# Memory attention on one Trainium2 core: the weighted sum of gathered rows moved from VectorE to TensorE

## Chip, cores and metric

The kernel runs on 1 core of one Trainium2 chip. The metric is the device time of one launch in microseconds (us), as the median of several runs.

## What is computed

The whole program is four graph layers, each followed by a feed-forward layer, on a state `x` of 2048 tokens by 128 features. The change lies in the last layer only, a product-key memory whose picked keys and values are used in a causal attention with 8 heads:

```python
q = (x @ Wq).reshape(b, n, HEADS, DIM) * DIM ** (-0.5)
kv_scores, indices = _pk(x, Wq_pk, pk_keys)          # 16 weights (a softmax) and 16 row numbers per token and head
ind = indices + offsets[None, None, :, None]
k = jnp.einsum('bnhk,bnhkd->bnhd', kv_scores, keys_table[ind])
v = jnp.einsum('bnhk,bnhkd->bnhd', kv_scores, values_table[ind])
sim = jnp.einsum('bihd,bjhd->bhij', q, k)             # masked to the causal half, softmax, times v, then @ Wo
```

`_pk` takes the 16 best of 128 scores on each of two sides, forms the 256 sums, and takes the 16 best of these. The two `einsum`s over `k` are what the change touches: each token's key and value are a sum of 16 table rows, each times its own weight. Everything is float32.

## The kernel before

The tokens are cut into 16 tiles of 128, so there are 8 heads times 16 tiles, 128 tiles in all. In the code `c` counts the 32 tiles of two heads (`ROUND`), `r` runs over the four pairs of heads in a hardware loop on each engine, and `t` is the tile's place within its head. Tile `t` attends to tiles 0 to `t`, so its attention grows with `t` from one block of 128 columns to sixteen. All engines run their own list of instructions, written out by hand, and meet through semaphores.

For one tile the steps are:

- TensorE `sim` (L1766) multiplies the tile with the key map, and ScalarE `copy_sims` (L1833) takes the 256 scores to SBUF.
- VectorE `topk` (L1914 to L1977) finds the 16 best pairs and writes their row numbers to `row_i`; ScalarE `softmax16` (L1837) and VectorE `weights` (L1983, L1986) make the 16 weights `w16`.
- GpSimd (L1757) issues 16 indirect DMAs for the tile, each of which brings one row of 256 numbers (key and value side by side) to each of the 128 partitions. It waits for the row numbers (`idx_ready`) and for one of four slots of `rows` to be free (`ws_done`). Four gathers share one semaphore of `rows_in`.
- VectorE `add_pick` (L1905 once, L1908 fifteen times) multiplies each gathered 128x256 block by its weight and adds it up in `kv`. The last of the 16 frees the slot.
- TensorE transposes the key half of `kv` (L1786), ScalarE copies it to `kT` (L1849), and TensorE computes the scores of the tile against all keys so far into PSUM banks 0 to 3 (L1773).
- VectorE `row_max` (L1991 to L2002), ScalarE `exponentials` (L1844, L1845), TensorE transposes of the probabilities (L1798) with ScalarE copies (L1856), the product with the values (L1803), its copy (L1859), the output matrix (L1806), and VectorE `add_out` (L2009 to L2017).

The steps of several tiles are interleaved. In its step `c` VectorE runs `topk` of tile `c+3`, `weights` of `c+2`, `row_max` of `c-2` and `add_out` of `c-3`, and the sixteen picks of tile `c` are placed one at a time between the dependent instructions of those, in fixed order; so `row_max(c-2)` stands behind picks that wait for rows of tile `c`. TensorE's step `c` is: wait for the exponentials of `c-2` (`exd`), keys and scores of `c-1`, `sim` of `c+5`, output of `c-2`. ScalarE's step is `softmax16(c+3)`, `exponentials(c-2)`, `copy_keys(c-1)`, `copy_sims(c+5)`, `output(c-2)`. At the second tile of each head TensorE also computes the 2048 queries of the head (L1780), and ScalarE copies them (L1874).

Of the kernel before, what the change touches and what calls it, by code (L numbers as in the profile page):

```python
# [21 lines left out]
def build(nc, io, upto=99):  # L22

    with ExitStack() as ctx:
# [1604 lines left out]
        with ExitStack() as p0:  # L1629
            SLOTS = 4  # L1630
            half_w = sb("half_w", [DK, H8 * 2, P], scope=p0)
            half_k = sb("half_k", [DK, H8 * 2, KEYS], scope=p0)
# [3 lines left out]
            qT, kT, prob = (ring[:, k, :] for k in range(3))  # L1636
# [16 lines left out]
            kv = sb("kv", [P, 2, NT, 2 * P], scope=p0)  # L1653

            with ExitStack() as s1, nc.Block() as block:
# [28 lines left out]
                @block.vector  # L1684
                def _(dve):

                    dve.memset(qT[:, :], 0.0)
                    dve.memset(kT[:, :], 0.0)
                    dve.memset(oT[:, :], 0.0)
                    dve.memset(wo[:, 0, :], 0.0)  # L1690
                    dve.memset(r2[:, :, :], 1.0)
                    dve.wait_ge(c_set, 2)
                    dve.tensor_copy(iota16[:, :], iota16_i[:, :])

            with ExitStack() as s2, nc.Block() as block:
# [17 lines left out]
                w16 = sb("w16", [P, SLOTS, TOP], scope=s2)  # L1713
                row_i = sb("row_i", [P, SLOTS, TOP], I32, s2)
# [5 lines left out]
                         "kt_mm", "kt_cp", "s_mm", "mx", "exd", "tr_mm", "pt_cp", "pv", "o_cp", "y_mm", "y_acc", "dstep", "act_step")  # L1720
# [29 lines left out]
                def _(pool):  # L1750
                    with pool.Fori(0, H8) as h:
                        for t in range(NT):
# [3 lines left out]
                            for k in range(TOP):  # L1756
                                pool.indirect_dma_start(rows[:, t % SLOTS, k, :], None, io["tables"],  # L1757
                                                        bass.IndirectOffsetOnAxis(ap=row_i[:, t % SLOTS, k:k + 1], axis=0)).then_inc(rows_in[t % SLOTS][k // 4], 16)

                @block.tensor  # L1760
                def _(pe):
# [7 lines left out]
                    def scores(c):  # L1769
                        t = c % NT  # L1770
# [10 lines left out]

                    def keys_and_scores(r, c):
                        _, half, t = place(c)
                        pe.wait_ge(S["ws_done"], r * ROUND + c + SLOTS + 1)
                        pe.wait_ge(S["sim_cp"], r * ROUND + c + 7)
                        pe.transpose(bank[4][:, 2 * KEYS:2 * KEYS + P], kv[:, half, t, 0:P], ident[:, :]).then_inc(S["kt_mm"], 1)  # L1786
                        pe.wait_ge(S["kt_cp"], r * ROUND + c + 2)
                        if t == 0:
                            pe.wait_ge(S["q_cp"], r * 8 + c // NT * 4 + 4)
                        scores(c)  # L1790
# [19 lines left out]
                    scores(-2)  # L1810
# [3 lines left out]
                    with pe.Fori(0, H8 // 2) as r:  # L1814
                        for c in range(ROUND):
# [7 lines left out]
                    keys_and_scores(H8 // 2, -1)  # L1823
# [5 lines left out]
                def _(act):  # L1829
# [17 lines left out]
                    def copy_keys(r, c):  # L1847
                        act.wait_ge(S["kt_mm"], r * ROUND + c + 2)
                        act.copy(tile(kT, c % NT), bank[4][:, 2 * KEYS:2 * KEYS + P]).then_inc(S["kt_cp"], 1)  # L1849
# [13 lines left out]
                    for n in range(5):  # L1863
                        copy_sims(0, n)
                        if n >= 2:
                            softmax16(0, n - 2)
                    with act.Fori(0, H8 // 2) as r:
# [11 lines left out]
                    copy_keys(H8 // 2, -1)  # L1879
# [5 lines left out]
                def _(dve):  # L1885
                    K = {"n": 0, "sum": 0}
# [11 lines left out]
                    def add_pick(r, c, k):  # L1898

                        _, half, t = place(c)  # L1900
                        row, w, acc = rows[:, t % SLOTS, k, :], w16[:, t % SLOTS, k:k + 1], kv[:, half, t, :]
                        if k % 4 == 0:
                            dve.wait_ge(rows_in[t % SLOTS][k // 4], r * (ROUND // SLOTS * 64) + (c // SLOTS + 1) * 64)
                        if k == 0:
                            K["sum"] = done(dve.tensor_scalar(acc, row, w, None, ALU.mult))  # L1905
                            return
                        after(K["sum"])
                        ins = dve.scalar_tensor_tensor(out=acc, in0=row, scalar=w, in1=acc, op0=ALU.mult, op1=ALU.add)  # L1908
                        if k < TOP - 1:
                            K["sum"] = done(ins)  # L1910
                        else:
                            ins.then_inc(S["ws_done"], 1)

                    def topk(r, c, pick):  # L1914

                        slot, b = c % SLOTS, best[:, c % 2, :]
# [33 lines left out]
                        pick(0)  # L1950
# [3 lines left out]
                        pick(1)  # L1954
# [178 lines left out]
```

## Time and profile before

| | |
|---|---|
| runs | 4136.85 us median of 3 (4135.53 to 4141.35) |
| profiled execution | span 4154.9 us from its first to its last instruction; the page gives no other time of it |
| VectorE busy | 2707.5 us (65%) |
| TensorE busy | 2308.5 us (56%), mean granted clock 0.744 |
| GpSimd busy | 2155.3 us (52%) |
| ScalarE busy | 838.8 us (20%) |
| DMA | 402.46 MB, mean 97 GB/s |

The profiled execution lies 18 us above the median. The last layer takes the span from about 1444 us to the end. Busy shares are averages over layers of very different kinds, so what bounds the last layer is read in that stretch alone. In the rows below, GpSimd is POOL, VectorE is DVE, ScalarE is ACT, TensorE is PE for matmuls and PEld for weight loads. A float32 matmul shows as two MATMUL records, a transpose as one.

### The profile page before, as it was taken

The page shows a single profiled execution, that of the slowest core. Times are in us where ns is not written, and L with a number is a line of the kernel's source. Part 1 is how long each engine was busy: PE and PEld are TensorE (multiplying, and loading weights), DVE is VectorE, ACT ScalarE, POOL GpSimd, SP SyncE. Part 2 cuts the span into 40 slices and gives each one's busy share as a digit, 9 for nine tenths or more (in the row PEclk, how much of TensorE's full clock was granted, in tenths as well). Part 3 has the DMA queues.
Part 4 walks back from the last instruction along what each step waited for, and adds up shares of the span by engine and source line. Part 5 has one row for each costly group of instructions (what it writes and reads, how often), then busy time and mean ns, then how long its engine had stood idle before and what let it go on. Part 6 is the DMA issues. An engine that isn't in the chain of part 4 may idle for free. (4 is left out here: it accounts for less than half of the span.)

```text
span 4154.9 us, 38701 instructions
## 1 busy us (share of the span) xinstructions
PE 2308.5 (56%) x8603; PEld 1352.1 (33%) x8604; DVE 2707.5 (65%) x9650; ACT 838.8 (20%) x2176; POOL 2155.3 (52%) x2268
## 2 busy tenths in 40 slices
PE   8799469487799833453462453354344345345345
PEld 3333244236446422332231232232232223123124
DVE  7655332547324287777777777777777777777775
ACT  0265110010023111221121121121122122112112
POOL 0000110113200077777777777777777777777773
PEclk9899778659898966775775675676576577677567
DMA  4220114015431433333333333333333333333332
GB/s 150 85 81 31 47 54 165 9 38 165 125 129 42 137 97 102 103 102 102 102 103 102 101 103 103 103 104 102 101 102 103 102 103 104 102 103 102 103 102 62
DMA packets 179884, 402.46 MB, mean 97 GB/s; under 512 B 43707, under 2 KB 92867, under 8 KB 170948
## 3 DMA queue, kind: packets, MB, share of 16 engines
q0 software_dynamic: 103424, 279.19, 23.6%
q1 hardware_dynamic: 62404, 114.47, 8.1%
q10 hardware_dynamic: 13824, 6.30, 0.5%
q8 instruction: 74, 1.21, 0.1%
q14 instruction: 158, 1.29, 0.1%
HBM read 392.84 MB, written 6.95 MB: 96 GB/s over the span
## 5 line engine op out<-in xcount | busy, mean ns | idle before, releaser
L1757 POOL DMA_INDIRECT table_rows<-in_tables,row_i x2048 | 2020.0, 986 | 639.3 <-issue 623.1
L1908 DVE SCALAR_TENSOR_TENSOR kv<-table_rows,w,kv 128x256 f32<-128x256 f32 x1920 | 920.1, 479 | 604.8 <-DMA table_rows<-in_tables,row_i 604.5
L1786 PE MATMUL psum<-ident,kv 128*128 128x128 f32 x129 | 58.0, 449 | 1269.8 <-ACT ring L1845 1269.8
L1773 PE MATMUL psum<-ring 128*128 128x512 f32 (+3 forms) x656 | 471.0, 875 | 49.5 <-ACT ring L1849 49.5
L1786 PEld LDWEIGHTS psum<-ident,kv 128*128 128x128 f32 x129 | 22.8, 177 | 1297.0 <-issue 1205.4
L1803 PE MATMUL psum<-ring,kv 128*128 128x128 f32 x2238 | 298.0, 289 | 88.3 <-ACT ring L1856 75.3
L1844 ACT ACTIVATE ring<-psum,neg_m 128x1792 f32<-128x1792 f32 (+14 forms) x122 | 137.4, 1126 | 1023.9 <-DVE neg_m L2000 1023.7
L1803 PEld LDWEIGHTS psum<-ring,kv 128*128 128x128 f32 x2238 | 271.2, 198 | 124.9 <-ACT ring L1856 113.4
L1773 PEld LDWEIGHTS psum<-ring 128*128 128x128 f32 x656 | 183.8, 303 | 278.9 <-issue 190.3
L772 POOL MEMSET zero<- 128x2560 f32 x1 | 2.2, 2232 | 467.5 <-POOLq L155 467.5
L635 PE MATMUL psum<-a_pos,G_pos 128*128 128x512 f32 x384 | 183.0, 613 | 19.0 <-DVE m_neg L568 19.0
L1798 PE MATMUL psum<-ident,ring 128*128 128x128 f32 x1119 | 177.0, 297 | 17.3 <-ACT ring L1856 15.6
L1856 ACT COPY ring<-psum 128x512 f32<-128x512 f32 (+2 forms) x328 | 158.4, 526 | 38.4 <-PE psum L1798 31.3
L1798 PEld LDWEIGHTS psum<-ident,ring 128*128 128x128 f32 x1119 | 145.9, 154 | 58.0 <-ACT ring L1856 31.2
L1833 ACT COPY sims<-psum 128x256 f32<-128x256 f32 x133 | 49.6, 373 | 570.1 <-PE psum L1766 558.0
L1993 DVE TENSOR_REDUCE m<-psum 128x1 f32<-128x1792 f32 (+14 forms) x122 | 149.9, 1229 | 0.0
L1359 POOL DMA_DIRECT2D node_w<-in_fff_w x96 | 51.6, 538 | 176.7 <-PE psum L1403 95.3
L1383 DVE SCALAR_TENSOR_TENSOR picked_tok<-node,nrel,scaled 128x128 f32 x384 | 109.4, 347 | 47.5 <-PE psum L1403 29.0
L1403 PE MATMUL psum<-picked_tok,node_w 128*128 128x128 f32 x768 | 112.4, 292 | 42.9 <-DMA node_w<-in_fff_w 39.8
L1675 POOL MEMSET yacc<- 128x2048 f32 x1 | 1.8, 1806 | 225.0 <-POOLq L155 225.0
L1403 PEld LDWEIGHTS psum<-picked_tok,node_w 128*128 128x128 f32 x768 | 95.4, 196 | 60.6 <-issue 60.6
L1766 PE MATMUL psum<-key_map,hT 128*128 (+1 forms) x266 | 105.8, 488 | 9.4 <-ACT sims L1833 9.4
(532 smaller groups left out, 4393.2 us busy)
## 6 DMA issues: line engine op xcount, KB each, us to landing
ring<-in_adjT SPq DMA_DIRECT2D x80, 1024.0 KB, 4.9
table_rows<-in_tables,row_i POOLq DMA_INDIRECT x2048, 2.8
node_w<-in_fff_w SPq DMA_DIRECT2D x192, 64.0 KB, 2.1
node_w<-in_fff_w ACTq DMA_DIRECT2D x96, 64.0 KB, 2.0
node_w<-in_fff_w POOLq DMA_DIRECT2D x96, 64.0 KB, 2.3
ew<-in_moe_w SPq DMA_DIRECT2D x8, 514.0 KB, 3.9
l_ew<-in_l_ew SPq DMA_DIRECT2D x1, 1536.0 KB
h_scat<-zero SPq DMA_DIRECT2D x1, 1280.0 KB, 5.3
```

Source lines behind the costliest of these rows:

```text
L635: pe.matmul(bank[b + k][:, :], G[h][:, s, k * P:(k + 1) * P], a_part[h][:, s, :], start=first, stop=last)
L1383: ins = dve.scalar_tensor_tensor(out=picked[:, k, :], in0=node[:, :, :].rearrange("p l t -> p (l t)")[:, bass.ds(x[u], P)], scalar=nrel[:, ...
L1403: ins = pe.matmul(psum[:, bass.ds(o[u], P)], wt[:, k, :], picked[:, k, :], start=False, stop=False, skip_group_check=True)
L1757: pool.indirect_dma_start(rows[:, t % SLOTS, k, :], None, io["tables"], bass.IndirectOffsetOnAxis(ap=row_i[:, t % SLOTS, k:k + 1], axis=0) ...
L1766: pe.matmul(bank[4][:, 0:2 * KEYS], tile(hT, t), key_map[:, bass.ds(r * 2 + head, 1), :].rearrange("p a k -> p (a k)"), start=True, stop=T ...
L1773: ins = pe.matmul(bank[b][:, 0:w], tile(qT, t), kT[:, b * CW:b * CW + w], start=True, stop=True)
L1798: ins = pe.transpose(bank[5 + (banks_before(t) + b) % 2][:, (j % 4) * P:(j % 4 + 1) * P], tile(prob, j), ident[:, :])
L1803: ins = pe.matmul(bank[7][:, P:2 * P], kv[:, half, j, P:2 * P], probT[:, j, :], start=(j == 0), stop=(j == t))
L1844: act.activation(prob[:, 0:t * P], psum[:, 0:t * P], ACT.Exp, bias=neg_m[:, 0:1], accum_out=r2[:, c % 2, 0:1])
L1856: act.copy(probT[:, 4 * b:4 * b + w, :].rearrange("p t d -> p (t d)"), bank[5 + (banks_before(t) + b) % 2][:, 0:w * P]).then_inc(S["pt_cp" ...
L1908: ins = dve.scalar_tensor_tensor(out=acc, in0=row, scalar=w, in1=acc, op0=ALU.mult, op1=ALU.add)
L1993: dve.tensor_reduce(m2[:, 0:1], psum[:, 0:t * P], AX, ALU.max)
```

## The change

TensorE now forms the weighted sum. ScalarE builds for each of the 16 picks a 128x128 matrix that has the tile's weights on its diagonal (`spread_weights`, the identity times a column of `w16`), two tiles deep in the new tensor `diag`. TensorE's `combine` does two accumulating matmuls per pick into bank 4: one with the key half of the gathered rows as weights and the diagonal matrix as moving operand, which gives the keys transposed, and one with the diagonal matrix as weights and the value half as moving operand. ScalarE's `copy_kv` takes both halves to `kv` in one copy; the separate transpose and `kT` are gone, and the scores read the transposed keys from `kv`. The 16 picks leave VectorE's list, whose order becomes `row_max`, `add_out`, `topk`, `weights`. `w16` and `row_i` get eight slots in place of four. `half_w` and `half_k` move into `ring`, and the clearing of `kT` goes.

```diff
-            half_w = sb("half_w", [DK, H8 * 2, P], scope=p0)
-            half_k = sb("half_k", [DK, H8 * 2, KEYS], scope=p0)
+            half_w = ring[0:DK, 2, :].rearrange("p (k d) -> p k d", d=P)
+            half_k = ring[0:DK, 3, :].rearrange("p (k d) -> p k d", d=KEYS)
...
+            diag = sb("pick_diag", [P, 2, TOP, P], scope=p0)
...
-                    dve.memset(kT[:, :], 0.0)
...
-                w16 = sb("w16", [P, SLOTS, TOP], scope=s2)
-                row_i = sb("row_i", [P, SLOTS, TOP], I32, s2)
+                w16 = sb("w16", [P, 2 * SLOTS, TOP], scope=s2)
+                row_i = sb("row_i", [P, 2 * SLOTS, TOP], I32, s2)
...
+                    def scores(r, c):
+                        _, half, t = place(c)
+                        pe.wait_ge(S["kv_cp"], r * ROUND + c + 2)
+                        if t == 0:
+                            pe.wait_ge(S["q_cp"], r * 8 + c // NT * 4 + 4)
                         for b in range(banks_of(t)):
-                            w = min(CW, (t + 1) * P - b * CW)
-                            ins = pe.matmul(bank[b][:, 0:w], tile(qT, t), kT[:, b * CW:b * CW + w], start=True, stop=True)
+                            w = min(4, t + 1 - 4 * b)
+                            ins = pe.matmul(bank[b][:, 0:w * P].rearrange("p (t d) -> p t d", d=P), tile(qT, t),
+                                            kv[:, half, 4 * b:4 * b + w, 0:P], start=True, stop=True)
                         ins.then_inc(S["s_mm"], 1)
+
+                    def combine(r, c):
+
+                        slot = c % SLOTS
+                        pe.wait_ge(S["diag_set"], r * ROUND + c + 1)
+                        pe.wait_ge(S["sim_cp"], r * ROUND + c + 7)
+                        for k in range(TOP):
+                            if k % 4 == 0:
+                                pe.wait_ge(rows_in[slot][k // 4], r * (ROUND // SLOTS * 64) + (c // SLOTS + 1) * 64)
+                            pe.matmul(bank[4][:, 2 * KEYS:2 * KEYS + P], rows[:, slot, k, 0:P], diag[:, c % 2, k, :],
+                                      start=(k == 0), stop=(k == TOP - 1))
+                            ins = pe.matmul(bank[4][:, 2 * KEYS + P:2 * KEYS + 2 * P], diag[:, c % 2, k, :], rows[:, slot, k, P:2 * P],
+                                            start=False, stop=(k == TOP - 1), skip_group_check=True)
+                        ins.then_inc(S["ws_done"], 1)
...
-                        pe.transpose(bank[4][:, 2 * KEYS:2 * KEYS + P], kv[:, half, t, 0:P], ident[:, :]).then_inc(S["kt_mm"], 1)
-                        pe.wait_ge(S["kt_cp"], r * ROUND + c + 2)
...
+                    pe.matmul(bank[4][:, 2 * KEYS:2 * KEYS + 2 * P], tile(qT, 0), qT[:, 0:2 * P], start=True, stop=True).then_inc(S["ws_done"], SLOTS)
+                    pe.wait_ge(S["ws_done"], SLOTS)
...
-                            keys_and_scores(r, c - 1)
+                            scores(r, c - 1)
                             sim(r, c + 5)
                             output(r, c - 2)
+                            combine(r, c)
...
+                    def copy_kv(r, c):
+                        _, half, t = place(c)
+                        act.wait_ge(S["ws_done"], r * ROUND + c + SLOTS + 1)
+                        act.copy(kv[:, half, t, :], bank[4][:, 2 * KEYS:2 * KEYS + 2 * P]).then_inc(S["kv_cp"], 1)
+
+                    def spread_weights(r, c, ks):
+
+                        act.wait_ge(S["w_set"], r * ROUND + c + 1)
+                        for k in ks:
+                            ins = act.mul(diag[:, c % 2, k, :], ident[:, :], w16[:, c % (2 * SLOTS), k:k + 1])
+                        if k == TOP - 1:
+                            ins.then_inc(S["diag_set"], 1)
...
                         for c in range(ROUND):
-                            softmax16(r, c + 3)
                             exponentials(r, c - 2)
+                            copy_kv(r, c - 1)
...
-                            copy_keys(r, c - 1)
                             copy_sims(r, c + 5)
+                            spread_weights(r, c + 1, range(0, TOP // 2))
                             output(r, c - 2)
+                            spread_weights(r, c + 1, range(TOP // 2, TOP))
+                            softmax16(r, c + 3)
...
-                        return done(dve.tensor_scalar(w16[:, c % SLOTS, :], e16[:, c % 2, :], e, None, ALU.mult))
+                        dve.tensor_scalar(w16[:, c % (2 * SLOTS), :], e16[:, c % 2, :], e, None, ALU.mult).then_inc(S["w_set"], 1)
...
                         for c in range(ROUND):
-                            def pick(k):
-                                add_pick(r, c, k)
-                            topk(r, c + 3, pick)
-                            pick(7)
-                            weights(r, c + 2, pick)
-                            pick(9)
-                            row_max(r, c - 2, pick)
-                            pick(12)
-                            add_out(r, c - 3, pick)
-                            pick(15)
+                            row_max(r, c - 2)
+                            add_out(r, c - 3)
+                            dve.wait_ge(S["ws_done"], r * ROUND + c + 1)
+                            topk(r, c + 3)
+                            weights(r, c + 2)
```

## Rows read from the trace of the kernel before

**Rows 1.** The page: span, busy times, GpSimd's share in 40 slices.

```profile
span 4154.9 us, 38701 instructions
PE 2308.5 (56%) x8603; PEld 1352.1 (33%) x8604; DVE 2707.5 (65%) x9650; ACT 838.8 (20%) x2176; POOL 2155.3 (52%) x2268
...
POOL 0000110113200077777777777777777777777773
```

**Rows 2.** View of line 1757: durations in ns, waits before it, waits for it.

```profile
L1757 POOL DMA_INDIRECT table_rows<-in_tables,row_i x2048: 945/949/1269, 1458.3 to 4101.4; - x187
...
  issue: 623.1, 2044
  DVE row_i L1977: 15.9, 3
...
  DVE kv L1908: 604.5, 363
...
DMA to landing us min/median/max: 2.7/2.8/4.5
```

**Rows 3.** Stretches: us, busy us (instructions) of PE, PEld, DVE, ACT, POOL; clock.

```profile
1458.25:1478.70 20.45, 1.22 (x2) 0.50 (x2) 19.59 (x99) 1.55 (x6) 15.59 (x16) 0.50 0.35 97
...
1500.20:1521.00 20.80, 15.16 (x95) 11.54 (x95) 19.27 (x72) 9.54 (x24) 15.95 (x16) 1.00 0.36 105
...
sum 2697.00, PE 1171.56 PEld 745.34 DVE 2035.55 ACT 534.76 POOL 2020.03; mean PE 146.44 PEld 93.17 DVE 254.44 ACT 66.85 POOL 252.50
```

**Rows 4.** Timeline, 3010 to 3019 us: start us, us, instruction, idle before it.

```profile
3010.77 0.95 POOL L1757 DMA_INDIRECT table_rows<-in_tables,row_i  x1 [0.30 <-issue]
3010.80 0.48 DVE L1908 SCALAR_TENSOR_TENSOR kv<-table_rows,w,kv 128x256 f32<-128x256 f32 x1
...
3017.04 1.23 POOL L1757 DMA_INDIRECT table_rows<-in_tables,row_i  x1 [0.30 <-issue]
3017.34 0.17 DVE L1957 TENSOR_SCALAR ij_i<-best_i 128x16 uint32<-128x16 uint32 x1
```

**Rows 5.** Groups by line, 1500 to 4100 us: count, busy us, mean ns, idle before.

```profile
L1908 DVE SCALAR_TENSOR_TENSOR kv<-table_rows,w,kv 128x256 f32<-128x256 f32 x1894 | 907.7, 479 | 604.0 <-DMA table_rows<-in_tables,row_i 603.8
...
L1905 DVE TENSOR_SCALAR kv<-table_rows,w 128x256 f32<-128x256 f32 x126 | 53.5, 424 | 0.0
...
L1833 ACT COPY sims<-psum 128x256 f32<-128x256 f32 x126 | 47.0, 373 | 537.7 <-PE psum L1766 537.7
...
L1849 ACT COPY ring<-psum 128x128 f32<-128x128 f32 x126 | 33.5, 266 | 73.5 <-PE psum L1786 73.5
```

**Rows 6.** Timeline of TensorE at two head starts, and around tiles of low clock.

```profile
1507.62 3.69 PE L1780 MATMUL psum<-hT,wq 128*128 128x512 f32 x8 [2.28 <-ACT ring L1845]
...
1514.27 1.14 PE L1798 MATMUL psum<-ident,ring 128*128 128x128 f32 x8 [0.24 <-ACT ring L1856]
1516.09 3.84 PE L1803 MATMUL psum<-ring,kv 128*128 128x128 f32 x32 [0.68 <-ACT ring L1856]
...
2163.88 5.87 PE L1780 MATMUL psum<-hT,wq 128*128 128x512 f32 x8 [4.04 <-ACT ring L1845]
...
2247.39 1.06 PE L1766 MATMUL psum<-key_map,hT 128*128 x2
...
2249.98 2.08 PE L1803 MATMUL psum<-ring,kv 128*128 128x128 f32 x8 [0.68 <-ACT ring L1856]
```

**Rows 7.** One short stretch around those tiles, columns as in group 3.

```profile
2240.00:2250.00 10.00, 4.70 (x12) 2.69 (x12) 7.86 (x34) 2.28 (x7) 7.56 (x9) 0.50 0.34 101
```

**Rows 8.** Waits of all engines: us in total, times, longest.

```profile
PE psum L1786 <- ACT ring L1845: 1269.8, 121, 29.2
```

**Rows 9.** Timeline of the end.

```profile
4101.41 0.95 POOL L1757 DMA_INDIRECT table_rows<-in_tables,row_i  x1 [0.30 <-issue]
...
4121.46 0.27 ACT L1849 COPY ring<-psum 128x128 f32<-128x128 f32 x1 [0.56 <-PE psum L1786]
4121.77 6.54 PE L1773 MATMUL psum<-ring 128*128 128x512 f32 x8 [0.36 <-ACT ring L1849]
```

More of the change, by code:

```diff
@@ L1635, in build @@
             wo = sb("wo", [P, H8 + 1, P], scope=p0)
-            qT, kT, prob = (ring[:, k, :] for k in range(3))
+            qT, prob = ring[:, 0, :], ring[:, 2, :]
             probT = ring[:, 3, :].rearrange("p (t d) -> p t d", t=NT)
@@ L1809, in _ @@
                     pe.matmul(bank[7][:, 2 * P:3 * P], oT[:, :], wo[:, 0, :], start=True, stop=True).then_inc(S["y_mm"], 1)
-                    scores(-2)
+                    for b in range(banks_of(NT - 2)):
+                        w = min(CW, (NT - 1) * P - b * CW)
+                        ins = pe.matmul(bank[b][:, 0:w], tile(qT, 0), qT[:, 0:w], start=True, stop=True)
+                    ins.then_inc(S["s_mm"], 1)
+                    pe.matmul(bank[4][:, 2 * KEYS:2 * KEYS + 2 * P], tile(qT, 0), qT[:, 0:2 * P], start=True, stop=True).then_inc(S["ws_done"], SLOTS)
+                    pe.wait_ge(S["ws_done"], SLOTS)
                     pe.sem_inc(S["q_mm"], 4)
@@ L1866, in _ @@
                             softmax16(0, n - 2)
+                    spread_weights(0, 0, range(TOP))
                     with act.Fori(0, H8 // 2) as r:
                         for c in range(ROUND):
-                            softmax16(r, c + 3)
                             exponentials(r, c - 2)
+                            copy_kv(r, c - 1)
                             if c % NT == 1:
@@ L1885, in _ @@
                 def _(dve):
-                    K = {"n": 0, "sum": 0}
+                    K = {"n": 0}
                     def done(ins):
@@ L1896, in after, with topk @@
                         dve.wait_ge(S["dstep"], step_no)
[L1898 to L1916, printed above, removed]
+                    def topk(r, c):
+                        slot, b = c % (2 * SLOTS), best[:, c % 2, :]
                         v = [sims[:, c % 2, p * KEYS:(p + 1) * KEYS] for p in range(2)]
@@ L1949, in topk @@
                         second = done(dve.max(b[:, 8:16], pair_rest[:, :]))
-                        pick(0)
                         after(second)
@@ L1967, in topk @@
                         marked = done(ins)
-                        pick(4)
                         hv = hot[:, :, :, :].rearrange("p k s i -> p k (s i)")
@@ L1983, in weights, with row_max @@
                         inverted = done(dve.reciprocal(e, e))
-                        pick(8)
                         after(inverted)
-                        return done(dve.tensor_scalar(w16[:, c % SLOTS, :], e16[:, c % 2, :], e, None, ALU.mult))
-                    def row_max(r, c, pick):
+                        dve.tensor_scalar(w16[:, c % (2 * SLOTS), :], e16[:, c % 2, :], e, None, ALU.mult).then_inc(S["w_set"], 1)
+                    def row_max(r, c):
                         t = c % NT
@@ L2003, in row_max, with add_out @@
                         ins.then_inc(S["mx"], 1)
-                    def add_out(r, c, pick):
+                    def add_out(r, c):
                         t, q = c % NT, r2[:, c % 2, :]
@@ L2018, in add_out @@
                                                  op0=ALU.mult, op1=ALU.add).then_inc(S["y_acc"], 1)
-                    def no_pick(k):
-                        pass
                     dve.sem_inc(S["sim_read"], 2)
-                    dve.sem_inc(S["ws_done"], SLOTS)
                     after(done(dve.memset(head_base[:, :], -float(KEYS * KEYS))))
                     for n in range(3):
-                        topk(0, n, no_pick)
+                        topk(0, n)
                         if n < 2:
-                            after(weights(0, n, no_pick))
+                            weights(0, n)
                     with dve.Fori(0, H8 // 2) as r:
```

41 lines of the change are left out of this document (10 added, 31 removed).

## The prediction

> **What bounds the kernel now.** I read the page first. VectorE is the busiest engine over the whole span, but from slice 15 on GpSimd stands at a flat 7 tenths [rows 1], and a flat line in a stage whose work per tile grows from one block to sixteen means that this engine sets the pace. So the second view is that of its one line, the gathers: 2048 of them from 1458.3 to 4101.4 us, in 2643.1 us, or 1.291 us from start to start, 20.65 us a tile. GpSimd's waits for another engine come to 16 us, nearly all before the first gather; the rest of its idle time is 0.305 us of "issue" after each one (623.1 us over 2044) [rows 2]. It is never held up, by row numbers or by slots. What waits is VectorE, 604.5 us for rows to land [rows 2]. VectorE was busy 2035.6 us of these 2697 [rows 3], but the picks are work that waits for GpSimd. ScalarE (535) and TensorE (1172) have more room still [rows 3]. The change takes work from an engine that isn't the bound. Outside the gathers' 2643 us it can only touch what lies before 1458 us and after 4101 us.
>
> **What the gathers cost at the least.** A gather's median is 949 ns and its mean 986 ns (2020.0 us over 2048 on the sum row) [rows 2, 3]. At 949 plus 305 ns the same 2047 steps take 2567 us, so 76 us, 0.60 us a tile, are an excess of some gathers over the rest. The timeline shows where it arises: a gather beside picks alone takes 0.95 us, one with a short TENSOR_SCALAR in its first third (L1957) takes 1.23 us [rows 4]. In steps 1 and 2 of the prologue VectorE runs `topk` and `weights` of two tiles without picks between them, beside 16 gathers: these take 20.45 us with 15.59 us busy, or 25 ns over the median each, 0.4 us for two passes of top-k. A full step takes 20.80 with 15.95 busy, 0.74 over 16 x 1.254 = 20.06 us [rows 3].
>
> **Part by part.**
> VectorE loses 16 picks a tile: 1920 x 0.479 + 128 x 0.424 = 974 us [rows 5], of 2036. It keeps about 8.3 us a tile against a pace of 20.65. On the path this is worth nothing by itself, as VectorE's idle time grows by as much.
>
> What it may be worth is the excess. The instructions that a slow gather lies beside all stay; but without picks they stand together, in some 5 us of top-k instead of spread over ten, and touch fewer gathers. Bounds: nothing is left of the excess (-76 us), or the short instructions, which now fall at any phase of a gather, hit one more gather a tile at the dearest price in the rows (1.23 - 0.95 = 0.28 us, +36 us). The nearest row is the prologue with its 0.2 us a pass; `row_max` and `add_out` come on top, say 0.1 to 0.15. I take 0.35 us a tile in place of 0.60: -0.25 x 128 = -32, rounded to -30 us.
> The Trainium skill (GPSIMD Engine Reference, Key points) says that GpSimd shares its SBUF interfaces with VectorE and contends with instructions in a two-port mode or with two SBUF inputs. A pick has two SBUF inputs, and yet the gather beside it has its median length [rows 4], so here the trace speaks for the short instructions and against the picks; by the page the removal of 1920 of them would give back more than I take.
>
> TensorE gains 32 matmuls of 128 columns a tile, 64 records, and loses one transpose (0.47 us). The nearest rows are those of L1803, the same shape with a weight load each: 3.84 us for 32 records, 0.12 each, in one place, and 2.08 for 8, up to 0.26 each, in another [rows 6]. The first lies in a stretch with granted clock 1.00, the 2.4 GHz level [rows 3], the second at the end of one with 0.50, the 1.2 GHz level [rows 7]. So `combine` takes 7.7 us or 14 to 16.6 us. A whole step of TensorE for an average tile (8.5 blocks) at the high level: scores by the four 512-column matmuls of 3.69 us, 0.23 a block, 8.5 x 0.23 = 2.0; `sim` 0.6; transposes 8.5 x 0.14 = 1.2; values 17 x 0.12 = 2.0; output 0.5, two records and their drain; `combine` 7.7; 14.0 us of work. Waits inside the step: for `copy_kv` a hop of 0.36 [rows 9] and 0.37 = 0.75 (the copy of 128x256 from PSUM costs the 373 ns of L1833 against 266 of L1849 [rows 5]); for the probabilities' copies 0.7 [rows 6]; for `oT` one more hop, 0.35; and a new one: ScalarE does eight `spread_weights` between `copy_sims` and the first of those copies. No row has that form; bounds are 0.2 and 0.4 us each, I take 0.3 by L1849's 0.27, so 2.4 us, of which transposes cover 0.5 to 1: 1.7 us. Sum 17.5 us a tile, under 20.65. At the low level the work doubles nearly: 27 + 3.5 = 30 us, over it. The head's queries add 3.7 to 5.9 us once in 16 tiles [rows 6].
> Which level holds? TensorE now idles 10.5 us on average before a tile (1269.8 us in 121) [rows 8] and starts low. After 2.28 us of idle between tiles the queries still ran at the high level (3.69 us), after 4.04 us not (5.87) [rows 6]. In the changed kernel either TensorE keeps up, then it may run low while it waits for rows; or it falls behind, then it is dense, its waits are under 2.5 us, and it rises to the high level, at which it catches up. So its mean pace is GpSimd's. Four slots let GpSimd run three tiles (60 us) ahead of `combine`; heads' ends (t = 12 to 15, 20 to 23 us a step) cost a lag of some 5 us that the buffer takes. Worth on the path: 0.
>
> The new waits. TensorE's `combine(c)` waits for the diagonals, the sims and four times for rows; queued behind it are the scores of `c`, the output of `c-1` and `sim` of `c+6`. Who waits for them is ScalarE and VectorE, for steps that lead to the row numbers of tile `c+4`, 60 us before GpSimd wants them. ScalarE's `copy_kv` waits for `combine`, with `copy_sims`, `spread_weights` and the output's copies behind it; its load rises by 16 x 0.3 = 4.8 us a tile to about 9. VectorE's wait for `ws_done` is on a step three tiles back. `topk` now stands behind `row_max` and `add_out`, so behind TensorE, with the same 60 us of slack. Slots of `w16`, `row_i` and the moved `half_w`, `half_k` cost nothing; the cleared `kT` lay beside GpSimd's longer memsets. All this is hidden by the slots: if that cover goes, each tile costs TensorE's step.
>
> Before the first gather TensorE does one more matmul of 256 columns and a wait on itself: by L1766's 1.06 us [rows 6], +1 us (0.6 to 1.5).
>
> The end. The last gather starts at 4101.41 and the span ends 53.5 us later [rows 1, 9]. In between VectorE's `row_max` was held behind picks waiting for rows, so that TensorE had two tiles of scores to do after the last rows; the scores of the last tile started only at 4121.77, after the copy at 4121.46, and then ran low, 6.54 us [rows 9]. From that copy to the end are 33.4 us. In the changed kernel `row_max(30)` and its exponentials are done while the last rows come. The last rows land 2.8 us after the last start [rows 2], eight matmuls of `combine` take 1.9, TensorE's lag at the end of a head adds 4 to 6: at 8.7 to 10.7 us `ws_done` is up, 0.4 us later the copy starts, and from it 33.5 us run as before, less 3 because TensorE has just been dense (3.69 us in place of 6.54 for 2048 columns [rows 6, 9]). Sum 39.6 to 41.6 against 53.5: -12 to -14. Ends: no lag and all of it, -18; a lag of a whole step at the low level, -2. I take -12.
>
> **Sum.** -30 - 12 + 1 = -41 us: 4154.9 becomes 4114 on the profiled execution; the median of the runs lies 18 us lower, so 4096.
>
> **Rivals.**
> (A) The gathers stay as slow as they are: the excess follows the instructions' number, which is all but the same. Then -12 + 1: 4126. For it: no row proves that a pick-free pass costs less in the steady state.
> (B) The excess grows by up to 36 us with only the end's gain: 4130 to 4162. For it: the short instructions were locked to the landing of rows and now fall at any phase.
> (C) TensorE becomes the bound. Mechanism: waits inside its step (1.7 us behind `spread_weights`, 0.7, 0.75, and those for rows) keep it at the low level, so a step costs 30 us at worst. With a share f of its work at the high level the step is 17.5 f + 30 (1 - f); it passes 20.65 us when f falls under 0.75. At one half it is 23.8, +3.1 x 128 = +400 us: 4530. For it: the granted clock of the stage is between 0.5 and 1.0 now [rows 3, 7], and steps with small t run low throughout [rows 6]. Against it: idle of 2.28 us did not lower it, and a TensorE that lags has no longer ones.
> The Trainium skill (TensorE: Matmul & The Clock Gate, HAM oscillation) says that matmul bursts between waits for data fall back to the low clock each time. That is the mechanism of (C), and the trace agrees for today's tiles, which start low after their 10.5 us.
> (D) The change does not do what it says for the time: gathers as before and the end given back by TensorE's lag: 4135 to 4140.
>
> **Chances.** Forecast 0.60, A 0.15, B 0.08, C 0.12, D 0.05. About 0.2% (8 us) is what a measurement of this kernel can tell from no change. Faster: the forecast nearly always, and most of A, 0.74; within 0.2%: the rest of A, and D, 0.11; slower: B, C, 0.15. The range runs from 4060 (excess nearly gone, best end) to 4140 (well into B); C and the upper part of B are left out.
>
> **What would show it.** Right: L1757's line still without waits on row numbers or slots, its mean between 949 and 986 ns, last start 20 to 45 us earlier; VectorE's waits gone from DMA to TensorE; `combine`'s records at 0.12 us where dense; 38 to 44 us from the last start to the end. Wrong: GpSimd waiting for `ws_done` (C), L1757's mean at or over 986 ns (A, B), an end longer than 48 us (D).

## The result and the profile after

The changed kernel takes 4074.3 us (median of 4, 4073.2 to 4077.0); the kernel before, in the runs beside it, 4138.3 us. The ratio is 0.9848, with a 95% interval of 0.9835 to 0.9861: 64 us faster, where 41 were forecast. The time lies in the forecast's range (4060 to 4140), but the largest term of the sum had the wrong mechanism and less than half its size.

The page after, the same lines as in [rows 1]:

```profile
span 4073.1 us, 54565 instructions
PE 3145.0 (77%) x16668; PEld 2339.2 (57%) x16669; DVE 2012.5 (49%) x7601; ACT 1423.1 (35%) x4240; POOL 2083.9 (51%) x2268
...
POOL 0000110023300057777777777777777777777774
...
L1757 POOL DMA_INDIRECT table_rows<-in_tables,row_i x2048 | 1948.8, 952 | 639.6 <-issue 616.5
```

VectorE lost 695 us of busy time (the forecast's 974 was a sum of durations, which counts time twice where neighbouring instructions overlap) and TensorE gained 837. GpSimd's flat line is still there; the view below shows that it ends earlier. The view of line 1757, against [rows 2]:

```profile
L1757 POOL DMA_INDIRECT table_rows<-in_tables,row_i x2048: 942/946/1247, 1458.8 to 4030.2; - x187
...
  issue: 616.5, 2024
  DVE row_i L1980: 18.6, 9
  PE psum L1790: 4.6, 15
...
  PEld psum L1788: 91.2, 56
  PE psum L1788: 80.2, 50
```

GpSimd waits for a slot 4.6 us in all, so it is still the bound. The gathers go from 1458.8 to 4030.2: 2571.4 us against 2643.1, or 72 us less, nearly the whole excess of 76 that the forecast had worked out. The mean is 952 ns against 986; the median moved by 3 ns only. The rest by the spans: the start is 0.5 us later, and from the last gather's start to the end are 4073.1 - 4030.2 = 42.9 us against 53.5, or -10.6. The sum is -81.8 us between the two profiled executions.

TensorE during one late step, and at the start of the last tile:

```profile
4020.23 3.46 PE L1776 MATMUL psum<-kv,ring 128*128 128x512 f32 x8 [0.55 <-ACT kv L1864]
4023.53 0.59 PE L1766 MATMUL psum<-key_map,hT 128*128 x2
4023.96 1.04 PE L1806 MATMUL psum<-ident,ring 128*128 128x128 f32 x8
4027.39 0.92 PE L1806 MATMUL psum<-ident,ring 128*128 128x128 f32 x6 [2.40 <-ACT ring L1879]
4029.00 6.28 PE L1811 MATMUL psum<-ring,kv 128*128 128x128 f32 x28 [0.69 <-ACT ring L1879]
4035.63 0.49 PE L1814 MATMUL psum<-wo,attn_oT 128*128 x2 [0.36 <-ACT attn_oT L1882]
...
4043.30 0.37 ACT L1864 COPY kv<-psum 128x256 f32<-128x256 f32 x1 [2.98 <-PE psum L1790]
```

The wait of 2.40 us is the one behind eight `spread_weights`; the product with the values after it takes 0.22 us a record, the low level of the clock, where [rows 6] has 0.12. The weighted sum itself runs from 4035.96 to 4043.1, 64 records at 0.11.

### The profile page after: what moved, and what is told of

It is laid out like the page before. It is cut to its first block and busy times, and to the rows that moved or that the text cites. A ratio compares the mean times of both kernels' runs of the same rounds, so it can differ in the third digit from the quotient of the medians.

```text
span 4073.1 us, 54565 instructions
## 1 busy us (share of the span) xinstructions
PE 3145.0 (77%) x16668; PEld 2339.2 (57%) x16669; DVE 2012.5 (49%) x7601; ACT 1423.1 (35%) x4240; POOL 2083.9 (51%) x2268
## 5 line engine op out<-in xcount | busy, mean ns | idle before, releaser
L1757 POOL DMA_INDIRECT table_rows<-in_tables,row_i x2048 | 1948.8, 952 | 639.6 <-issue 616.5
L1788 PE MATMUL psum<-pick_diag,table_rows 128*128 128x128 f32 x4096 | 841.5, 289 | 80.6 <-DMA table_rows<-in_tables,row_i 80.2
L1790 PE MATMUL psum<-table_rows,pick_diag 128*128 128x128 f32 x4096 | 831.2, 286 | 0.0
L1788 PEld LDWEIGHTS psum<-pick_diag,table_rows 128*128 128x128 f32 x4096 | 666.1, 204 | 91.5 <-DMA table_rows<-in_tables,row_i 91.2
L1790 PEld LDWEIGHTS psum<-table_rows,pick_diag 128*128 128x128 f32 x4096 | 662.2, 203 | 0.0
L1870 ACT ACTIVATE pick_diag<-ident,w 128x128 f32<-128x128 f32 x2064 | 630.3, 390 | 0.0
L1811 PE MATMUL psum<-ring,kv 128*128 128x128 f32 x2238 | 412.2, 361 | 220.5 <-ACT ring L1879 220.5
L1811 PEld LDWEIGHTS psum<-ring,kv 128*128 128x128 f32 x2238 | 382.2, 267 | 254.3 <-ACT ring L1879 254.3
L1776 PE MATMUL psum<-kv,ring 128*128 128x512 f32 (+3 forms) x648 | 286.1, 575 | 94.1 <-ACT kv L1864 82.2
L1776 PEld LDWEIGHTS psum<-kv,ring 128*128 128x128 f32 x648 | 119.0, 200 | 224.1 <-issue 193.9
L1403 PE MATMUL psum<-picked_tok,node_w 128*128 128x128 f32 x768 | 112.6, 292 | 42.9 <-DMA node_w<-in_fff_w 36.9
```

Source lines behind the costliest of these rows:

```text
L1403: ins = pe.matmul(psum[:, bass.ds(o[u], P)], wt[:, k, :], picked[:, k, :], start=False, stop=False, skip_group_check=True)
L1776: ins = pe.matmul(bank[b][:, 0:w * P].rearrange("p (t d) -> p t d", d=P), tile(qT, t), kv[:, half, 4 * b:4 * b + w, 0:P], start=True, stop ...
L1788: pe.matmul(bank[4][:, 2 * KEYS:2 * KEYS + P], rows[:, slot, k, 0:P], diag[:, c % 2, k, :], start=(k == 0), stop=(k == TOP - 1))
L1790: ins = pe.matmul(bank[4][:, 2 * KEYS + P:2 * KEYS + 2 * P], diag[:, c % 2, k, :], rows[:, slot, k, P:2 * P], start=False, stop=(k == TOP ...
L1811: ins = pe.matmul(bank[7][:, P:2 * P], kv[:, half, j, P:2 * P], probT[:, j, :], start=(j == 0), stop=(j == t))
L1870: ins = act.mul(diag[:, c % 2, k, :], ident[:, :], w16[:, c % (2 * SLOTS), k:k + 1])
```

## Experiments

**Is the kernel before as its first profile shows it?** The same kernel, profiled again.

> The kernel before, profiled once more. Its first profiled execution had a span of 4154.9 us where the other runs of it lay near 4138, and its gathers took 2643 us from first to last start. Theory P (that execution was a long one in the gather stage): a span near 4137 us here with the gathers in about 2625 us, a mean of 977 ns or so. Theory Q (the 18 us lie elsewhere, or every profiled execution has them): gathers again in 2643 us, mean 986 ns.

It had a span of 4149.5 us (4152.1 us of device time), again above the 13 other runs beside it (median 4138.7, all between 4131.5 and 4146.2).

```profile
L1757 POOL DMA_INDIRECT table_rows<-in_tables,row_i x2048: 942/949/1265, 1459.1 to 4098.3; - x187
```

Gathers in 2639.2 us, the end in 51.2. So theory Q: the picture of the gathers holds, 4 us apart, but the spans of both profiled executions of this kernel lie 11 to 18 us over its median. The changed kernel's does not (4075.1 among 4073.2 to 4077.0). That is why the difference of the spans is 82 us and that of the medians 64. What makes this difference of 18 us is open.

**What slowed the gathers?** Four kernels give VectorE 16 useless instructions per step, in a spare tile that nobody reads, on top of the changed kernel. The first puts them between the dependent instructions, where the picks had been:

```diff
+                    def load(r, c, k):
...
+                        ins = dve.scalar_tensor_tensor(out=idle_out[:, :], in0=xT[:, 0:2 * P], scalar=eps[:, 0:1], in1=xT[:, 2 * P:4 * P], op0=ALU.mult, op1=ALU.add)
```

> The changed kernel with 16 extra SCALAR_TENSOR_TENSOR of 128x256 float32 per step on VectorE, two SBUF inputs each, placed between the dependent instructions as the picks were; they read xT and write a spare tile, and wait for no gathered rows. Theory 1, as in the prediction (slow gathers come from the short instructions, and there are fewer slow ones where these stand close together): most of the 72 us come back, gather mean 970 to 986 ns, about 4125 us. Theory 2 (a gather is only slowed where an instruction with two SBUF inputs stands next to a short one): the same here, 4110 to 4145 us. Theory 3 (VectorE's waits for landed rows locked the phases, the picks as such do nothing): gathers stay near 952 ns, 4074 to 4085 us.

The second has another instruction in the same places:

```diff
-                        ins = dve.scalar_tensor_tensor(...)
+                        ins = dve.max(idle_out[:, 0:8], xT[:, 0:2 * P])
```

> As the run before, but each extra instruction is a MAX8 over 256 float32 of SBUF, nearly as long (about 0.42 us) with a single SBUF input. Theory 1 (spreading the short instructions out is what costs): the same as with the picks, gather mean 970 to 986 ns, about 4125 us. Theory 2 (it takes two SBUF inputs next to a short instruction): gathers stay near 952 ns, 4074 to 4085 us.

The third has the first's instructions, all 16 behind `weights`:

```diff
                             weights(r, c + 2)
+                            for k in range(TOP):
+                                load(r, c, k)
```

> The changed kernel with the same 16 extra SCALAR_TENSOR_TENSOR, all in one block at the end of VectorE's step, so that the short instructions stand as close together as in the changed kernel. Theory 1: gathers near 952 ns, 4074 to 4085 us. Theory 2: nearly the same, as only one short instruction stands next to a pick, 952 to 956 ns. A fourth theory, the rule that two SBUF inputs contend with GpSimd by themselves: gather mean well over 970 ns, 4120 us or more.

The fourth has a single SBUF input, the form of L1905, in the first's places:

```diff
-                        ins = dve.scalar_tensor_tensor(...)
+                        ins = dve.tensor_scalar(idle_out[:, :], xT[:, 0:2 * P], eps[:, 0:1], None, ALU.mult)
```

> The changed kernel with 16 extra TENSOR_SCALAR of 128x256 float32 between the dependent instructions of VectorE's step, one SBUF input each, the form of the first pick (331 ns at the least). If only instructions with two SBUF inputs slow a gather: as with the extra MAX8, 4074 to 4085 us, gather mean 952 to 957 ns. If short instructions of this kind (the prediction's reading) or those that read one tensor through both ports slow it too: gather mean 965 ns or more, 4100 us or more.

The gathers' line in the page of each, count, busy us and mean ns; first with the picks mixed in:

```profile
L1758 POOL DMA_INDIRECT table_rows<-in_tables,row_i x2048 | 2016.6, 985 | 639.7 <-issue 614.1
```

with MAX8 mixed in:

```profile
L1758 POOL DMA_INDIRECT table_rows<-in_tables,row_i x2048 | 1956.9, 956 | 640.2 <-issue 619.5
```

with the picks in a block:

```profile
L1758 POOL DMA_INDIRECT table_rows<-in_tables,row_i x2048 | 1998.5, 976 | 639.6 <-issue 618.0
```

with TENSOR_SCALAR mixed in:

```profile
L1758 POOL DMA_INDIRECT table_rows<-in_tables,row_i x2048 | 1970.2, 962 | 639.7 <-issue 619.3
```

| added to each step of the changed kernel | us, median | against before (95%) | ns a gather | gathers, first to last start, us |
|---|---|---|---|---|
| nothing | 4074.3 | 0.9848 (0.9835 to 0.9861) | 952 | 2571 |
| 16 MAX8, one SBUF input | 4078.7 | 0.9853 (0.9837 to 0.987) | 956 | 2580 |
| 16 TENSOR_SCALAR, one SBUF input | 4094.1 | 0.9894 (0.9877 to 0.991) | 962 | 2593 |
| 16 picks in a block, two SBUF inputs | 4117.8 | 0.9951 (0.9934 to 0.9967) | 976 | 2621 |
| 16 picks mixed in, two SBUF inputs | 4140.0 | 1.0006 (0.9996 to 1.0015) | 985 | 2639 |

The picks alone, doing no useful work and waiting for no rows, take the gathers' whole gain away again: 2639 us from first to last start, as in the second profile of the kernel before. That rules out theory 3 (the waits for rows). They do not take back the gain at the end: 36.4 us follow the last start in that trace, against 51 to 53 before. So its span of 4135.5 us lies 14 and 19 us under the two of the kernel before, although the medians are the same (4140.0 and 4138.7); that is the open difference between profile and median once more. MAX8, which spreads the short instructions out as much, costs 4 ns; theory 1, the prediction's, falls. The block shows that a pick needs no short neighbour, so theory 2 falls as a full account. Timeline of GpSimd and VectorE with the block:

```profile
2996.02 8.34 DVE L1931 SCALAR_TENSOR_TENSOR idle_out<-xT,eps 128x256 f32<-128x256 f32 x16
2997.15 1.20 POOL L1758 DMA_INDIRECT table_rows<-in_tables,row_i  x1 [0.30 <-issue]
2998.66 0.95 POOL L1758 DMA_INDIRECT table_rows<-in_tables,row_i  x1 [0.30 <-issue]
2999.91 1.06 POOL L1758 DMA_INDIRECT table_rows<-in_tables,row_i  x1 [0.30 <-issue]
3001.28 0.94 POOL L1758 DMA_INDIRECT table_rows<-in_tables,row_i  x1 [0.31 <-issue]
3002.52 1.07 POOL L1758 DMA_INDIRECT table_rows<-in_tables,row_i  x1 [0.30 <-issue]
3003.90 0.95 POOL L1758 DMA_INDIRECT table_rows<-in_tables,row_i  x1 [0.31 <-issue]
```

In a run of picks with nothing between them every second gather takes 1.06 us or more, and every other one 0.95. The whole trace bears this out: of the 746 gathers that lie inside a block for at least 85% of their time, 49% take over 1.0 us, and 599 of the 618 pairs of neighbours among them are one of each kind. A single gather beside picks is thus no measure of what picks do, and a single one is what the prediction used. Picks in a block cost 24 ns each, 50 us over 2048, a little under what theory 4 expected (two SBUF inputs contend by themselves); mixed with short instructions a pick costs 33 ns (68 us over 2048). The two are not exclusive, and about a quarter of the price hangs on the mixture. TENSOR_SCALAR costs a third of a pick in place (21 us), more than MAX8 with the same single input (9 us), and its 962 ns and 4094 us lie between the two outcomes that were expected. Length is not what ranks them: the medians are 477 ns for the mixed pick, 347 for TENSOR_SCALAR and 420 for MAX8. But the three differ in more than their inputs. A pick reads 512 elements a partition and writes 256, TENSOR_SCALAR reads and writes 256, MAX8 reads 256 and writes 8. That the picks slow the gathers is shown; whether by the second input, by the amount read or by what is written is not, as no run varies one of these alone.

**Do the picks' places count in the kernel before?** Its own 16 picks are moved into one block at the end of VectorE's step.

```diff
-                            topk(r, c + 3, pick)
-                            pick(7)
...
+                            topk(r, c + 3, no_pick)
+                            weights(r, c + 2, no_pick)
+                            row_max(r, c - 2, no_pick)
+                            add_out(r, c - 3, no_pick)
+                            for k in range(TOP):
+                                add_pick(r, c, k)
```

> The kernel before with its 16 picks in one block at the end of VectorE's step, behind add_out, in place of between the dependent instructions. By the extra picks on the changed kernel (mixed 985 ns a gather, in a block 976 ns) the gathers should fall from 986 to about 976 ns, 20 us in all; as row_max then stands ahead of the picks that wait for rows, the end should shorten by 5 to 15 us: 4100 to 4115 us. If the position of the picks plays no role in the true kernel: 4125 to 4140 us.

It takes 4143.8 us, ratio 1.0011 (1.0002 to 1.0021), over both expected ranges: nothing was gained.

```profile
L1757 POOL DMA_INDIRECT table_rows<-in_tables,row_i x2048 | 2013.9, 983 | 638.8 <-issue 623.3
```

The mean is 983 ns against 984 to 986. VectorE's busy time rises to 2955 us with the same instructions, since in a block they overlap their neighbours less. The end did shorten, from the last start at 4095.9 to the span's end at 4142.3: 46.4 us against 51 to 53. But the time does not show it, and this kernel's profiled execution lies at its median where that of the kernel before does not. The quarter that the mixture cost on the changed kernel does not appear here; that difference stays open. In this kernel, then, the places of the picks change the gathers by 1 to 3 ns; taking the picks out changed them by 34.

**Does VectorE's new order count?** The changed kernel with the old order.

```diff
-                            row_max(r, c - 2)
-                            add_out(r, c - 3)
                             dve.wait_ge(S["ws_done"], r * ROUND + c + 1)
                             topk(r, c + 3)
                             weights(r, c + 2)
+                            row_max(r, c - 2)
+                            add_out(r, c - 3)
```

> The changed kernel with VectorE's old order, top-k and weights first, then row_max and add_out, still without picks. If the order alone made the gain at the end and the slow gathers, it goes back: 4085 us or more. If the picks' removal made both, no change: 4070 to 4080 us, gather mean near 952 ns, the end 42 to 44 us from the last gather's start.

4075.5 us, ratio 0.9845 (0.9829 to 0.9862), the gathers at 951 ns with the last at 4028.2 and the span 4072.6, so an end of 44.4 us. No change: neither gain comes from the order.

**How near is TensorE to being the bound?** First with half of the gathers; TensorE does all its matmuls and uses the first eight rows twice (the diff leaves that part out):

```diff
-                            for k in range(TOP):
+                            for k in range(TOP // 2):
                                 pool.indirect_dma_start(rows[:, t % SLOTS, k, :], None, io["tables"],
```

> The changed kernel with 8 gathers per tile in place of 16; TensorE still does 32 matmuls and uses the first eight rows twice, so the picked keys and values are not the reference's. GpSimd needs 10 us a tile, so what is left shows the pace of TensorE's own step. By the prediction's sum (17.5 us at the high clock) the last layer takes 17.5 x 128 = 2240 us in place of 2571 and the time is 4074 - 331 = 3743 us. By the trace of the changed kernel, in which TensorE waits for rows 80 us in all, the pace is (2571 - 80) / 128 = 19.5 us and the time 3995 us, unless a step without waits for rows holds the high clock for more of its work.

3950.0 us (one run), so 124 us less, where 3743 and 3995 were the two outcomes expected. The last layer's gather stage comes to 2571 - 124 = 2447 us: 19.1 us a tile. GpSimd now waits 1002 us for row numbers and 130 us for slots, so it is no longer the bound. Then with more matmuls and all gathers:

```diff
+                        for k in range(16):
+                            pe.matmul(bank[4][:, 2 * KEYS:2 * KEYS + P], diag[:, c % 2, k, :], diag[:, c % 2, k, :], start=True, stop=True)
                         for k in range(TOP):
```

> The changed kernel with 16 more matmuls of 128 columns per tile ahead of the weighted sum, 32 records, 3.6 us at 0.11 each; their result is overwritten. If TensorE's step is 17.5 us with room up to 20.1, it becomes 21.1, over the bound: + 1.0 x 128 = 130 us, 4200 us, with GpSimd waiting for slots. If the step is 19.5 us already and stays at its present clock, 23.1: + 380 us, 4450 us. If TensorE has over 3.6 us of room, no change: 4074 us.

4375.5 us, ratio 1.0565 (1.0547 to 1.0583), 301 us over the changed kernel and between the expected 4200 and 4450.

```profile
L1757 POOL DMA_INDIRECT table_rows<-in_tables,row_i x2048: 940/946/1247, 1455.4 to 4274.0; - x187
...
  PE psum L1792: 251.6, 46
```

GpSimd waits 252 us for slots, and 109 us follow the last gather: TensorE is the bound, as in rival C, though by added work and not by a low clock. The step is (2571 + 301) / 128 = 22.4 us, 3.3 over 19.1 for 3.6 us of added matmuls. So TensorE had 20.1 - 19.1 = 1.0 us of room a tile on average, not the 20.1 - 17.5 = 2.6 of the forecast's step.

**Why is TensorE's step 19.1 us?** The same half of the gathers, with the first eight diagonal matrices made while TensorE computes scores:

```diff
-                            copy_sims(r, c + 5)
                             spread_weights(r, c + 1, range(0, TOP // 2))
+                            copy_sims(r, c + 5)
                             output(r, c - 2)
```

> The early order with 8 gathers per tile, so TensorE's own pace shows (the picked keys and values are not the reference's). With the late order that was 3950 us, 19.1 us a tile. The wait behind the diagonal matrices was predicted at 1.7 us and read at 2.4 for large t; if it and the low clock behind it are what separates 19.1 from the predicted 17.5, the time here is near 3950 - 1.6 x 128 = 3745 us. If only half of it is: 3850 us. If the low clock has another cause: 3900 us or more.

3519.9 us (one run): 430 us less than with the late order, where 205 were the most expected. The step is (2571 - (4074.3 - 3519.9)) / 128 = 15.8 us. The stretch view with half the gathers, late order (columns as in [rows 3]):

```profile
1500.00:3900.00 2400.00, 1909.98 (x12505) 1667.66 (x12504) 1296.43 (x5709) 1090.58 (x3498) 938.11 (x992) 0.90 0.19 55
```

and early order:

```profile
1500.00:3400.00 1900.00, 1666.19 (x12041) 1440.93 (x12041) 1251.07 (x5516) 1054.15 (x3374) 926.55 (x978) 0.99 0.24 69
```

The granted clock goes from 0.90 to 0.99. The product with the values, min, median and longest record in ns, late:

```profile
L1811 PE MATMUL psum<-ring,kv x2238: 273/420/583, 1492.5 to 3938.1; 128*128 128x128 f32 x187
```

and early:

```profile
L1811 PE MATMUL psum<-ring,kv x2238: 274/275/582, 1493.2 to 3508.1; 128*128 128x128 f32 x187
```

With the late order TensorE waits 2.4 us before the transposes of 64 tiles (the later half of each head) and 2.9 us on average before the product with the values of the other 64; with the early order no wait at these places is over 1.8 us. So this wait costs 3.3 us a tile: itself, and the low clock of what stands behind it.

**A better version.** The early order with all gathers, and one with all sixteen matrices behind the output's copies:

> The changed kernel with the first eight diagonal matrices made before the copy of the new sims instead of after it, so while TensorE computes scores. TensorE's wait of 2.4 us for the probabilities' first copy should shrink to 0.5 us or less for tiles with t over 7 and by less for small t, and the product with the values behind it should run at 0.12 us a record more often. With GpSimd as the bound the gathers keep their 2571 us and only the end gains, 2 to 7 us: 4067 to 4072 us. If TensorE's lag costs nothing at the end either: 4074 us.

4065.4 us, ratio 0.9825 (0.9811 to 0.9838), 9 us under the changed kernel and 2 us under the expected range. The same late step as above, in this kernel:

```profile
4015.61 1.04 PE L1806 MATMUL psum<-ident,ring 128*128 128x128 f32 x8
4016.89 0.93 PE L1806 MATMUL psum<-ident,ring 128*128 128x128 f32 x6 [0.24 <-ACT ring L1879]
4018.49 3.39 PE L1811 MATMUL psum<-ring,kv 128*128 128x128 f32 x28 [0.68 <-ACT ring L1879]
```

The wait is 0.24 in place of 2.40 and the product 3.39 us in place of 6.28. The gathers take 2568.7 us (-2.7), and the end 4062.3 - 4026.6 = 35.7 in place of 42.9 (-7.2).

```diff
-                            spread_weights(r, c + 1, range(0, TOP // 2))
                             output(r, c - 2)
-                            spread_weights(r, c + 1, range(TOP // 2, TOP))
+                            spread_weights(r, c + 1, range(TOP))
```

> The changed kernel with all 16 diagonal matrices made after the output's copies on ScalarE. TensorE's wait of 2.4 us for the first copy goes, but ScalarE then has 4.9 us of these ahead of the exponentials and of the copy of kv, which TensorE waits for. With GpSimd as the bound the gathers keep their 2571 us, and only the end can change: 4069 to 4076 us.

4062.3 us, ratio 0.9819 (0.9803 to 0.9834), the lowest of the kernels that do the whole work; its interval and that of the early order overlap. It beat its expectation by 7 us: the end is 35.7 us here too, the gathers 2564.8. TensorE waits for rows 369 us, against 80 in the changed kernel: it now keeps up with GpSimd. All runs of both versions (4061 to 4069 us) lie under all of the changed kernel (4073 to 4077), but these were measured at different times. Against the kernel before, measured with each, the interval of the late placement lies just under the changed kernel's (0.9835 to 0.9861), and that of the early order touches it. So the gain of 9 to 12 us over the changed kernel is likely rather than settled; over the kernel before it is clear.

## Why the prediction was right or wrong

- **The bound: right.** The gathers set the pace before and after, and TensorE's 837 us of new work did not slow them while its step stayed under GpSimd's. With 16 more matmuls it did not.
- **The excess: wrong mechanism, and mis-sized.** The step that failed reads: "here the trace speaks for the short instructions and against the picks". The term was put at -30 us and measured -72 in the profiles (-68 against the second one). What the runs showed in its place is that the picks themselves slow GpSimd: put back without use, they brought the mean from 952 to 985 ns. The step rested on two gathers of [rows 4]. The one of 0.95 us beside picks says little, as beside a dense block half the gathers are of that length and the others take 1.06. The one of 1.23 us, put down to a short TENSOR_SCALAR, lay beside three picks as well, in lines of the same stretch that the forecast did not show:

```profile
3016.96 0.46 DVE L1908 SCALAR_TENSOR_TENSOR kv<-table_rows,w,kv 128x256 f32<-128x256 f32 x1
3017.04 1.23 POOL L1757 DMA_INDIRECT table_rows<-in_tables,row_i  x1 [0.30 <-issue]
...
3017.51 0.47 DVE L1908 SCALAR_TENSOR_TENSOR kv<-table_rows,w,kv 128x256 f32<-128x256 f32 x1
...
3018.02 0.48 DVE L1908 SCALAR_TENSOR_TENSOR kv<-table_rows,w,kv 128x256 f32<-128x256 f32 x1
```

The first trace as a whole spoke against the picks: its 676 gathers that no pick overlaps have a mean of 961 ns and hold 8 of the 76 us of excess, the other 1372 hold 68. The prologue's rows [rows 3], two passes of top-k without picks at 0.4 us for 16 gathers, pointed the right way, but I added `row_max` and `add_out` to them from no row, and the changed kernel's excess is only (952 - 946) x 2048 = 12 us. The Trainium skill (GPSIMD Engine Reference, Key points) has contention with two-port modes and with two SBUF inputs. By that rule, "the removal of 1920 of them would give back more than I take", and that is what happened. Two SBUF inputs are the dearest in the table, which agrees with the page but does not prove its reason, as said there. No run here shows which instruction used two ports.
- **TensorE's step: right in its work, wrong in the wait.** Predicted 17.5 us, measured 19.1. `combine` took 7.2 us against 7.7. The wait behind `spread_weights` was put at 1.7 us and read 2.4 to 2.9, and the argument "its waits are under 2.5 us, and it rises to the high level" failed at the 2.40 us wait: the records behind it ran at the low level. Without that wait the step was 15.8 us, where the sum without its 1.7 gives 17.5 - 1.7 = 15.8; so close a match is in part luck, as the sum leaves out the head's queries and some waits remain. The reading of 2.28 us of idle as harmless [rows 6] was again a sample of one. The cover was 1.0 us a tile instead of 2.6, and it sufficed. The Trainium skill (TensorE: Matmul & The Clock Gate, HAM oscillation) describes matmul bursts that start at the low clock after each wait for data. The trace agrees, at 0.22 us a record behind the 2.40 us wait, though this wait is for ScalarE and lies inside the step.
- **The end: right.** -12 forecast, -10.6 measured. The copy behind the weighted sum started 13.1 us after the last gather's start instead of 9.1 to 11.1, as TensorE was held up by the wait and the low clock named above, and from there to the end took 29.8 us against 30.5. With the wait gone (the early order) it is -17.8, near the bound of -18.
- **The start: right within its noise.** +1 forecast, +0.5 measured; over all kernels here the first gather starts between 1454.3 and 1462.6 us.
- **The median.** I set the profiled execution 18 us above the median before and after. After, it lies at the median. Against the profiles the forecast of -41 met -82, against the medians -64: part of the miss is hidden by that gap, whose cause is open. That 4074 lies in the range is owed to this and to the width of the range, whose lower end allowed for the excess to go without naming the picks as its cause. The forecast's own sign, a last start 20 to 45 us earlier, was missed: it came 71 us earlier.
- **The rivals.** A and B are refuted by the mean of 952 ns, D by the end of 42.9 us. C did not come, but the point at which TensorE becomes the bound was closer than it was put, and the run with 16 more matmuls passed it.

## What to carry to other kernels

Work moved off an engine that isn't the bound can still pay where it slows the bound's own instructions (here 986 against 952 ns a gather). Look at their mean against their median, and compare what lies beside the slow ones over many of them, not beside one or two. An engine with a granted clock is costed with its waits in place, since a wait of 2.4 us in mid-step also nearly doubled the time of the matmuls behind it (0.22 against 0.12 us a record). Where the bound stays elsewhere such a wait costs only the end, but it eats the room that hides the moved work, and moving eight small instructions on another engine gave it back (a step of 15.8 us in place of 19.1).

## What the runs showed that I had not expected

Sixteen instructions of VectorE with two SBUF inputs beside sixteen gathers cost the gathers 24 to 33 ns each, while MAX8 of nearly the same length (420 against 477 ns) cost 4. A wait of 2.4 to 2.9 us per tile on TensorE, 128 times, was worth 430 us when GpSimd no longer bound the stage, and the granted clock of the stage went from 0.90 to 0.99 with it. Halving the gathers in the early order took the time to 3520 us: beyond GpSimd's issue of rows, the kernel has some 540 us to give before the other engines stop it (TensorE was then busy for 1666 of 1900 us).
